# Self-attention stage: the order of its engines' programs, the loop order of two matmul groups, and the place of the output-bias addition

### What is the reference?

```python
def _L0_attn_ref(x, wq, bq, wk, bk, wv, bv, wo, bo):      # WINDOW = 32, 16 heads, dh = 8
    q = (x @ wq.T + bq).reshape(B, S, H, dh).transpose(0, 2, 1, 3)
    k = (x @ wk.T + bk).reshape(B, S, H, dh).transpose(0, 2, 1, 3)
    v = (x @ wv.T + bv).reshape(B, S, H, dh).transpose(0, 2, 1, 3)
    scores = jnp.einsum('bhqd,bhkd->bhqk', q, k) * scale
    scores = scores + _sliding_window_bias(S)[None, None]
    attn = jax.nn.softmax(scores, axis=-1)
    out = jnp.einsum('bhqk,bhkd->bhqd', attn, v)
    out = out.transpose(0, 2, 1, 3).reshape(B, S, D)
    return out @ wo.T + bo
...
x = _layernorm(x + _L0_attn_ref(x, ...), axis=-1)         # the stage of the change
x = _layernorm(x + _L0_xattn_ref(ctx_1024, ctx_1024, x, ...), axis=-1)
...
```

### What was edited?

It acts in the self-attention stage alone.

- GpSimd stores the normalised pair ahead of the key expansion, and adds the output bias pair by pair into a new buffer `xbo`; the one addition over all of `x_tok` on DVE is gone, and DVE's residual addition reads `xbo`.
- PE's score matmuls and attend matmuls now loop over `half` (the sequence of the pair, which picks output partitions 0 to 63 or 64 to 127) outside and over heads inside; before it was the other way round. The attend stage is one block at the end of PE's step, and the transpose for the output stage moves ahead of the transpose stage.
- DVE's step begins with the normalisation; the scores stage runs through (mask, maximum, subtraction), and the whole transpose stage (sum, reciprocal, masked values) follows it.
- ACT moves `oT` ahead of the copy of the scores stage's `xdup`.

```diff
--- before.py
+++ after.py
@@ -412,6 +412,7 @@
         t = Tail(k, ctx, "sa", per=PER)
         sem = lambda name: k.sem(ctx, "sa_" + name)
         xdup = k.sb(ctx, "sa_xdup", [128, PER, 2, 2, S])
+        xbo = k.sb(ctx, "sa_xbo", [128, PER, D])
         qs = k.sb(ctx, "sa_qs", [128, PER, 2, SP])
         kf = k.sb(ctx, "sa_kf", [128, PER, 2, S])
         kexp = k.sb(ctx, "sa_kexp", [128, PER, 2, H0, S])
@@ -428,7 +429,7 @@
         late_weights_loaded = sem("late_weights_loaded")
         qs_zeroed, kq_ready, v_ready = sem("qs_zeroed"), sem("kq_ready"), sem("v_ready")
         q_kept, k_kept, v_kept, xdup_ready = sem("q_kept"), sem("k_kept"), sem("v_kept"), sem("xdup_ready")
-        rows_biased, keys_ready, scores_ready = sem("rows_biased"), sem("keys_ready"), sem("scores_ready")
+        xbo_ready, keys_ready, scores_ready = sem("xbo_ready"), sem("keys_ready"), sem("scores_ready")
         masked, max_ready, shifted = sem("masked"), sem("max_ready"), sem("shifted")
         exp_ready, sum_ready, rinv_ready = sem("exp_ready"), sem("sum_ready"), sem("rinv_ready")
         prT_ready, prT_kept = sem("prT_ready"), sem("prT_kept")
@@ -450,10 +451,13 @@
 
         @block.gpsimd
         def _(pool):
-            open_sems(pool, PER, keys_ready)
+            open_sems(pool, PER, xbo_ready, keys_ready)
             t.open_pool(pool)
 
             def step(i, s):
+                at = pair(i, s, "norm")
+                if at:
+                    t.pool_store(pool, *at)
                 at = pair(i, s, "project")
                 if at:
                     j, p = at
@@ -466,9 +470,13 @@
                                                   kf[:, p, half, :].unsqueeze(1).to_broadcast([128, H0, S]),
                                                   k.head_mask[:, :].unsqueeze(2).to_broadcast([128, H0, S]), ALU.mult)
                     done.then_inc(keys_ready, 1)
-                at = pair(i, s, "norm")
-                if at:
-                    t.pool_store(pool, *at)
+                at = pair(i, s, "attend")
+                if at:
+                    j, p = at
+
+                    pool.wait_ge(t.r_ready, last(j, p + 1, PER))
+                    pool.tensor_tensor(xbo[:, p:p + 1, :], k.x_tok[:, bass.ds(j * PER + p, 1), :],
+                                       k.bo_row0[:, :].unsqueeze(1), ALU.add).then_inc(xbo_ready, 1)
                 at = pair(i, s, "output")
                 if at:
                     t.pool_rstd(pool, *at)
@@ -481,21 +489,6 @@
             t.open_tensor(pe)
             pe.wait_ge(qs_zeroed, 1)
 
-            def attend(j, p, part):
-
-                if part == 0:
-                    pe.wait_ge(prT_kept, this(j, p + 1, PER))
-                    pe.wait_ge(v_kept, this(j, p + 1, PER))
-
-                    pe.wait_ge(o_kept, this(j, p, PER))
-                for hp in range(part * HP // 2, (part + 1) * HP // 2):
-                    for half in range(2):
-                        done = nc.tensor.matmul(psum[half * SP:(half + 1) * SP, 6, hp * 16:(hp + 1) * 16],
-                                                prT[:, p, hp, half * SP:(half + 1) * SP],
-                                                vexp[:, p, half, hp * 16:(hp + 1) * 16], start=True, stop=True)
-                if part:
-                    done.then_inc(o_ready, 1)
-
             def step(i, s):
                 at = pair(i, s, "project")
                 if at:
@@ -512,11 +505,18 @@
                     pe.wait_ge(keys_ready, this(j, p + 1, PER))
 
                     pe.wait_ge(masked, this(j, p, PER))
-                    for hh in range(2):
-                        for half in range(2):
+                    for half in range(2):
+                        for hh in range(2):
                             done = nc.tensor.matmul(psum[half * SP:(half + 1) * SP, hh, 0:8 * S], qs[:, p, half, :],
                                                     kexp[:, p, half, hh * 8:(hh + 1) * 8, :], start=True, stop=True)
                     done.then_inc(scores_ready, 1)
+                at = pair(i, s, "output")
+                if at:
+                    j, p = at
+                    pe.wait_ge(o_kept, this(j, p + 1, PER))
+
+                    pe.wait_ge(t.r_ready, this(j, p, PER))
+                    nc.tensor.transpose(psum[:, 7, 0:128], on[:, p, :], k.ident[:, :]).then_inc(oT_ready, 1)
                 at = pair(i, s, "transpose")
                 if at:
                     j, p = at
@@ -534,25 +534,12 @@
                         done = nc.tensor.matmul(psum[0:2 * S, 2, half * D:(half + 1) * D],
                                                 xdup[:, p, half, :, :], k.wvT0[:, :], start=True, stop=True)
                     done.then_inc(v_ready, 1)
-                at = pair(i, s, "output")
-                if at:
-                    j, p = at
-                    pe.wait_ge(o_kept, this(j, p + 1, PER))
-
-                    pe.wait_ge(t.r_ready, this(j, p, PER))
-                    nc.tensor.transpose(psum[:, 7, 0:128], on[:, p, :], k.ident[:, :]).then_inc(oT_ready, 1)
-                at = pair(i, s, "attend")
-                if at:
-                    attend(*at, 0)
                 at = pair(i, s, "norm")
                 if at:
 
                     pe.wait_ge(oT_kept, n(i, s, 4))
                     pe.wait_ge(t.r_ready, n(i, s, 5))
                     t.tensor_transpose(pe, *at, psum[:, 7, 256:384])
-                at = pair(i, s, "attend")
-                if at:
-                    attend(*at, 1)
                 at = pair(i, s, "output")
                 if at:
                     j, p = at
@@ -561,6 +548,19 @@
                     pe.wait_ge(t.feat_stored, n(i, s, 5))
                     nc.tensor.matmul(psum[:, 7, 128:256], oT[:, p, :], k.woT0[:, :], start=True, stop=True)\
                         .then_inc(y_ready, 1)
+                at = pair(i, s, "attend")
+                if at:
+                    j, p = at
+                    pe.wait_ge(prT_kept, this(j, p + 1, PER))
+                    pe.wait_ge(v_kept, this(j, p + 1, PER))
+
+                    pe.wait_ge(o_kept, this(j, p, PER))
+                    for half in range(2):
+                        for hp in range(HP):
+                            done = nc.tensor.matmul(psum[half * SP:(half + 1) * SP, 6, hp * 16:(hp + 1) * 16],
+                                                    prT[:, p, hp, half * SP:(half + 1) * SP],
+                                                    vexp[:, p, half, hp * 16:(hp + 1) * 16], start=True, stop=True)
+                    done.then_inc(o_ready, 1)
 
             steps.run(pe, step)
 
@@ -569,18 +569,8 @@
             open_sems(dve, PER, masked, max_ready, shifted, sum_ready, rinv_ready, o_kept, v_kept)
             t.open_vector(dve)
             dve.memset(qs[:, :, :, :], 0.0).then_inc(qs_zeroed, 1)
-            nc.vector.tensor_tensor(k.x_tok[:, :, :], k.x_tok[:, :, :],
-                                    k.bo_row0[:, :].unsqueeze(1).to_broadcast([128, PAIRS, D]), ALU.add).then_inc(rows_biased, 1)
-            dve.wait_ge(rows_biased, 1)
 
             def step(i, s):
-                at = pair(i, s, "transpose")
-                if at:
-                    j, p = at
-                    dve.wait_ge(exp_ready, this(j, p + 1, PER))
-                    nc.vector.reduce_sum(rs[:, p, :], pr[:, p, :, :], AX.X).then_inc(sum_ready, 1)
-                    dve.wait_ge(sum_ready, this(j, p + 1, PER))
-                    nc.vector.reciprocal(rinv[:, p, :], rs[:, p, :]).then_inc(rinv_ready, 1)
                 at = pair(i, s, "norm")
                 if at:
                     t.vector_normalise(dve, *at)
@@ -596,9 +586,17 @@
                                             .to_broadcast([128, 2, 8, S]), ALU.add).then_inc(masked, 1)
                     dve.wait_ge(masked, this(j, p + 1, PER))
                     nc.vector.reduce_max(mx[:, p, :], sm[:, p, :, :], AX.X).then_inc(max_ready, 1)
+                    dve.wait_ge(max_ready, this(j, p + 1, PER))
+                    nc.vector.tensor_tensor(sm[:, p, :, :], sm[:, p, :, :],
+                                            mx[:, p, :].unsqueeze(2).to_broadcast([128, H0, S]),
+                                            ALU.subtract).then_inc(shifted, 1)
                 at = pair(i, s, "transpose")
                 if at:
                     j, p = at
+                    dve.wait_ge(exp_ready, this(j, p + 1, PER))
+                    nc.vector.reduce_sum(rs[:, p, :], pr[:, p, :, :], AX.X).then_inc(sum_ready, 1)
+                    dve.wait_ge(sum_ready, this(j, p + 1, PER))
+                    nc.vector.reciprocal(rinv[:, p, :], rs[:, p, :]).then_inc(rinv_ready, 1)
                     dve.wait_ge(v_ready, this(j, p + 1, PER))
 
                     dve.wait_ge(o_ready, last(j, p + 1, PER))
@@ -606,19 +604,13 @@
                                             psum[0:2 * S, 2, 0:2 * D].rearrange("p (b d) -> p b d", b=2),
```

(28 more changed lines are left out.)

### Where does the old version spend its time?

One profiled execution on the slowest core, in us unless ns is written; L12 is line 12 of the kernel. 1 busy time (PEld: TensorE's weight loads), 2 busy tenths in 40 slices (PEclk: granted clock), 3 DMA queues, 4 the chain that ended last, 5 costly groups with the idle time before them and its releaser, 6 DMA issues. The chain is left out here.

```text
span 2004.8 us, 34454 instructions
## 1 busy us (share of the span) xinstructions
PE 1741.9 (87%) x10381; PEld 1252.0 (62%) x10381; DVE 1600.0 (80%) x2987; ACT 1187.2 (59%) x1868; POOL 812.7 (41%) x689
## 2 busy tenths in 40 slices
PE   4877886899945489999999999999999999994997
PEld 2554565788822357666666766666676666654886
DVE  4975665788857298888898888889888888966887
ACT  2432231777722277767777776777777777754553
POOL 3640111333333446364545546363544545322333
PEclk9988997799976599999999999999999999997998
DMA  5104774000000199988888888989888888971000
GB/s 193 75 0 147 288 288 155 36 1 0 1 0 0 48 202 190 188 174 189 177 180 183 177 189 172 191 174 188 174 185 183 173 187 176 185 126 71 6 5 10
DMA packets 623532, 264.96 MB, mean 132 GB/s; under 512 B 601564, under 2 KB 605692, under 8 KB 622716
## 3 DMA queue, kind: packets, MB, share of 16 engines
q1 hardware_dynamic: 623468, 264.19, 56.8%
HBM read 112.24 MB, written 0.92 MB: 56 GB/s over the span
## 5 line engine op out<-in xcount | busy, mean ns | idle before, releaser
L2341 ACT ACTIVATE xa_psum<-xa_psum,xa_negmax 128x1500 f32<-128x1500 f32 x224 | 332.7, 1485 | 204.3 <-DVE xa_negmax L2227 203.7
L2242 DVE SCALAR_TENSOR_TENSOR xa_h<-xa_psum,xa_rinv,xa_h 128x500 f16<-128x500 f32 x672 | 452.6, 728 | 0.6 <-ACT xa_h L2357 0.6
L2357 ACT ACTIVATE xa_h<-xa_psum,xa_rinv 128x1000 f16<-128x1000 f32 x448 | 372.2, 883 | 84.2 <-DVE xa_rinv L2234 82.2
L2223 DVE TENSOR_REDUCE xa_psum<-xa_psum 128x1 f32<-128x1000 f32 x224 | 269.7, 1204 | 97.9 <-PE xa_psum L2097 97.7
L2095 PE MATMUL xa_psum<-xa_c_hi,xa_q_hi 128*128 128x500 f32 x672 | 282.5, 420 | 27.7 <-DVE xa_h L2242 18.2
L2120 PE MATMUL xa_psum<-xa_prT,xa_n_hi 128*128 128x512 f16 (+1 forms) x768 | 272.9, 355 | 1.5 <-DMA xa_prT<-xa_h 1.3
L2122 PE MATMUL xa_psum<-xa_prT,xa_n_lo 128*128 128x512 f16 (+1 forms) x768 | 270.7, 352 | 0.0
L2121 PE MATMUL xa_psum<-xa_prT,xa_n_hi 128*128 128x512 f16 (+1 forms) x768 | 270.7, 352 | 0.0
L2096 PE MATMUL xa_psum<-xa_c_lo,xa_q_hi 128*128 128x500 f32 x672 | 262.7, 391 | 0.0
L2097 PE MATMUL xa_psum<-xa_c_hi,xa_q_lo 128*128 128x500 f32 x672 | 262.0, 390 | 0.0
L2014 POOL CAST xa_q_hi<-xa_q_full 128x896 fp32r<-128x896 f32 x32 | 29.9, 933 | 365.5 <-PE xa_psum L2097 354.5
(11 more groups left out here) (303 smaller groups left out, 3575.9 us busy)
## 6 DMA issues: line engine op xcount, KB each, us to landing
ctxN<-in_ctxP SPq DMA_DIRECT2D x16, 1536.0 KB, 9.3
xa_ctxP<-in_ctxP SPq DMA_DIRECT2D x32, 768.0 KB, 4.4
ctxT<-in_ctxT SPq DMA_DIRECT2D x16, 1500.0 KB, 6.3
xa_ctxT<-in_ctxT SPq DMA_DIRECT2D x32, 750.0 KB, 4.9
xa_prT<-xa_h SPq DMA_TRANSPOSE x192, 5.5
up<-in_F_up SPq DMA_DIRECT2D x1, 2048.0 KB, 9.3
down<-in_F_down SPq DMA_DIRECT2D x1, 2048.0 KB, 13.4
gate<-in_F_gate SPq DMA_DIRECT2D x1, 1024.0 KB, 4.8
```

Source lines behind the costliest of these rows:

```text
L2223: nc.vector.tensor_reduce(psum[:, bank + 1, W:W + 1], psum[:, bank:bank + 2, 0:W], AX.XY, ALU.max)\
L2242: nc.vector.scalar_tensor_tensor(h[:, H_SLOT[s], 1, a:z], psum[:, bank + j, 0:W], rinv[:, s % 2, :], h[:, H_SLOT[s], 0, a:z], ALU.mult, AL ...
L2341: nc.scalar.activation(psum[:, bank:bank + 3, 0:W], psum[:, bank:bank + 3, 0:W], ACT.Exp, bias=negmax[:, s % 2, :], accum_out=rs[:, s % 2, ...
L2357: nc.scalar.activation(h[:, H_SLOT[s], 0, a * W:z * W].rearrange("p (a c) -> p a c", c=W), psum[:, bank + a:bank + z, 0:W], ACT.Identity, ...
```

### What were the times without the change?

| | |
|---|---|
| median of 3 runs | 2003.78 us (2003.26 to 2006.69) |
| the profiled execution, its own time | 2006.69 us |
| its span in the profile | 2004.8 us |
| mean granted TensorE clock | 0.942 |
| busy over the span | PE 87%, PE weight loads 62%, DVE 80%, ACT 59%, GpSimd (POOL) 41% |
| first and last residual addition of the self-attention stage (start) | 49.8 us, 146.9 us |

### What was predicted before the run?

DVE set the pace at 7.04 us a self-attention step; PE was to become the limit at 8.3 us. Plus 17 us on some 13 steps, 2 filling, 2 slow clock: plus 21 us, 2025 us, range 2002 to 2038.

### What happened to the run time?

Slower: a run takes 0.69% more time than it did.

The changed kernel takes 2018.76 us in the median (2016.23 to 2021.9), against 2005.13 us for the kernel before in the same comparison: a ratio of 1.0069, with a 95% interval of 1.0056 to 1.0083. It is slower by 13.6 us, inside the range given, and slower was the likeliest side. The profiled execution has a span of 2016.3 us and the same mean granted clock as before, 0.942.

A forecast was written before the change was run, and what follows sets the result against it.

The forecast's parts named there:

- Step 1: Self-attention, DVE: normalisation falls from 1.15 to some 0.3 us, wait for GpSimd's scale some 0.8 us; alone about 7.0 us per step.
- Step 2: Self-attention, GpSimd: key expansion moves behind the store, no longer beside the 1.15 us normalisation; no term for its new neighbour.
- Step 3: Self-attention, PE loops: score matmuls plus 1.3 us, attend plus 0.8 us; PE limits at 8.3 us per step, 17 us altogether.
- Step 4: Stretches at a granted clock below 1, as the 0.90 of the profile: some 2 us more.
- Step 5: Self-attention pipeline: filling adds 2 us; no term for the drain.
- The way named for the other side: Self-attention: PE keeps its slack, shorter normalisation less scale wait saves up to 0.5 us a step: 1997 us; faster 0.12.

### Why the prediction came near the time, and which of its steps were wrong

**The main cause.** In each step of the self-attention stage GpSimd expands the keys (`sa_kexp`, two instructions, 3.3 us) and DVE subtracts the row maxima from the scores (`sa_sm<-sa_sm,sa_mx`, 1.09 us). The change puts the two beside each other, and they hold each other up. When the subtraction reads scores and maxima from SBUF and an expansion instruction got there first, it stands still until that instruction ends: 2.63 us for 1.09. Of the 13.6 us that the kernel lost, this is behind most of the 10.3 us that the eleven steady steps lost: six of them became 8.5 to 8.7 us long, and in all six the subtraction could end only 0.94 or 0.95 us behind the expansion. With the maxima moved to PSUM and all else of the change kept, every subtraction took 1.09 us, the eleven steps took 78.8 us in place of 87.5 us (77.2 us before), and the kernel 2010.17 us in place of 2018.76 us (ratios to before 1.0027 and 1.0069). The other way round, only moving GpSimd's store ahead of the expansion in the kernel before made the subtraction 1.86 us in the mean and the kernel 5.7 us slower (2011.58 against 2005.85 us).

What is not separated is the share of PE's clock. In four of the six long steps PE's score matmuls ran at 1.2 GHz and DVE waited for them too, 4.3 us in all, while the subtractions of the six took 4.6 us too long. With the maxima in PSUM the steady part of the trace has two stretches at 1.2 GHz (from about 59 and 130 us) in place of four, and DVE waited 0.55 us for PE in all; the trace is that of the fastest of ten executions. Whether the block brings the slow stretches about was not tried.

The Trainium skill, in "SBUF — State Buffer", section "Who interferes with whom", says that GpSimd has DVE's second pair of ports as its only one, that a DVE instruction with two SBUF inputs contends with a GpSimd instruction that reads SBUF, and that the later of the two waits for the whole instruction of the other. The traces don't show the ports, but they agree with the rest: 2.63 us when the expansion was first, 4.28 us for the expansion (3.33 alone) when the subtraction was first, and neither when the maxima came from PSUM (1.09 and 3.34 us).

**Step 1, right: what DVE's front end gains and loses cancels.** I said that the normalisation would fall from 1.15 to about 0.3 us, since the expansion no longer runs beside it, and that DVE would wait 0.8 us for the scale instead. It took 0.35 us and waited 0.72 to 0.85 us in most steps. (Before, it took 1.15 us only in every second step and some 0.95 us in the others.) Steps without a blocked subtraction are 7.11 us, 7.04 before. That the bias addition, now in the pipeline, would cost nothing ahead of it was right too: the first normalisation came 0.1 us later.

**Step 2, wrong by omission: the expansion moved, and I asked only what it left.** I had put down the long normalisation to the expansion, and had GpSimd start the expansion later, but didn't ask which DVE instruction it would then meet. The profile before has the lengths: the store ends 0.75 us behind the start of a short normalisation (129.38 to 130.13 us), and the expansion behind it lasts 3.3 us; mask and maximum take 1.1 us each, so the subtraction starts 2.5 us behind, in the middle of the expansion. This step was missing from the sum; with the block taken out the eleven steps were 8.7 us shorter.

**Step 3, wrong: PE becomes the limit.** I read the 1.72 us of the eight score matmuls as two column halves of PE at work at once because `half` was the inner loop, and expected 3.0 us with `half` outside. They took 1.73 us. The order mattered only for the 16-column attend matmuls: 1.83 us, against 1.11 us with the loop orders alone turned back, near the 0.8 us that I had estimated for it. At full clock PE's slack held that: with the loops turned back the kernel took 2018.12 us, no gain. With the whole program of PE put back it took 2021.41 us. So the 17 us that I put on the steady steps stood for 10 us that came from elsewhere, and the forecast of 2025 us was near 2018.76 us by luck.

**Step 4, not confirmed: a share for the slow clock.** I had added 2 us for stretches at 1.2 GHz. There were more of them after (four in the steady steps, at about 58, 82, 113 and 130 us, 3.4 us each; two before), and in them the score matmuls took up to 3.3 us and DVE waited up to 1.3 us. But there the subtraction came later and was held up less (1.10 + 1.43 us against 0 + 2.63 us at full clock), and both kinds of step were 8.65 us long. So beside the block the slow clock shows no cost of its own in these steps. Without the block it has one: with the maxima in PSUM a step in which DVE waited 0.39 us for PE took 7.60 us in place of 7.11 us. With PE's whole program of before put back it shows too: two steps in which DVE waited 1.63 and 1.72 us for PE took 9.08 us.

**Step 5, wrong: filling and drain.** I had added 2 us for filling the pipeline; it cost 0.1 us. The drain had no term of its own and cost 3.6 us.

**The way named for the other side** was that PE keeps its slack if the alternation of halves doesn't matter, and that the kernel then gets faster, 1997 us. At full clock PE did keep its slack, and the kernel was still slower: this way too left out the blocked subtraction.

**What stays.** Some 5 us remain with the block gone (ratio 1.0027). The drain accounts for about half: its four steps take 19.4 us before, 23.0 after and 22.3 us with the maxima in PSUM. In it DVE waits for the attend matmuls, which now stand at the end of PE's step (0.86 and 2.22 us ahead of two of the last multiplies). With PE's whole program put back the drain took 21.3 us, so PE's order explains 1.7 of the 3.6 us. How the rest divides between DVE's order and the clock of 1.2 GHz there, which the drain had before the change as well, was not tried.

### What carries over to other kernels?

When a change shifts a GpSimd instruction, lay its whole span over DVE's new order and mark each DVE instruction that reads two SBUF tensors (or, as the normalisation here, slowed beside GpSimd before): the block moves with the instruction and can land on a costlier neighbour. If the meeting can't be avoided, put the smaller input into PSUM; that freed both engines here. A forecast near the measured time proves no cause: only undoing one part at a time showed that PE's new order and loops, on which most of this one rested, did not make the steady steps longer.

### What did the runs show of the hardware that was not expected?

- The same two instructions at the same offsets (0.86 and 2.50 us behind the normalisation) gave 7.11 or 8.66 us, by which of them went first. The short outcome came only in every second step; with PE's loops turned back eight steps of eleven were long in place of six.
- A step can hold two waits and pay for one: a start 1.10 us later through a slow clock shortened the subtraction by 1.20 us (2.63 to 1.43 us).
- Eight fp32 matmul records with 448 columns into 64 output partitions took 1.73 us one half after the other and 1.72 us alternating; 32 records with 16 columns took 1.83 and 1.11 us.
